# Column offsets of a graph layer's scatter sums loaded into VectorE registers eight at a time

**Profiler page.** The page is one execution under the profiler, slowest core; times in us unless marked ns, Lnnn a source line. Parts: engine busy times, 40 slices in busy tenths (PEclk is TensorE's granted clock), DMA queues, the critical chain, the costliest instruction groups (busy, mean ns, idle before and its releaser), DMA issues.

```text
span 1205.7 us, 26020 instructions
## 1 busy us (share of the span) xinstructions
PE 1046.5 (87%) x7416; PEld 745.5 (62%) x7416; DVE 877.6 (73%) x2677; ACT 633.0 (52%) x1498; POOL 859.5 (71%) x910
## 2 busy tenths in 40 slices
PE   4967787776999999999899999988999889769987
PEld 2744344444787877767676767766777656546634
DVE  8548888884688778888578888678888664363185
ACT  6977665664354366766466767557677340000033
POOL 5438777776777777777777777777777777777255
PEclk9976655566999999999989999999999999889978
DMA  6434555555777776656666656665555577866532
GB/s 212 140 118 147 176 178 173 167 166 180 201 221 196 213 207 173 175 162 172 175 175 162 171 159 169 174 182 164 161 166 163 164 205 195 195 193 179 179 33 82
DMA packets 100419, 205.70 MB, mean 171 GB/s; under 512 B 29570, under 2 KB 48336, under 8 KB 99611
## 3 DMA queue, kind: packets, MB, share of 16 engines
q1 hardware_dynamic: 74804, 146.92, 40.8%
q0 software_dynamic: 25472, 57.11, 18.8%
HBM read 171.73 MB, written 32.22 MB: 169 GB/s over the span
## 4 chain that ended last, share of the span: by engine, by line
PE 45%; DVE 16%; issue 11%; POOL 10%; DMA 6%; DVEq 5%; ACT 5%; SPq 0%; ACTq 0%; POOLq 0%
PE ps L1584 22%; PE ps L1531 10%; POOL q L780 10%; PE ps L1550 7%; DMA q<-node_table,src_g 4%; DVE big L1199 3%; DVEq L1154 3%; DVE big L1341 3%; PE ps L1534 3%; DVE q L1208 2%; DVE big L1186 2%; PE ps L1589 2%; DVE mask L1172 2%; ACT big L823 1%; DMA out_dram<-q 1%
## 5 line engine op out<-in xcount | busy, mean ns | idle before, releaser
L780 POOL DMA_INDIRECT q<-node_table,src_g x796 | 788.2, 990 | 252.2 <-issue 222.9
L1584 PE MATMUL ps<-big,q 128*128 128x298 bf16 (+2 forms) x2940 | 527.4, 300 | 8.7 <-DMA q<-product_parts 7.9
L896 ACT ACTIVATE hot_b<-iota_b,q 128x128 bf16<-128x128 bf16 x848 | 269.8, 389 | 209.0 <-PE ps L1550 208.8
L1531 PE MATMUL ps<-mask,q 128*128 128x96 f32 x1592 | 275.1, 300 | 71.7 <-DVE mask L1172 71.6
L1584 PEld LDWEIGHTS ps<-big,q 128*128 128x128 bf16 x2940 | 266.4, 99 | 110.2 <-DMA q<-product_parts 8.1
L1531 PEld LDWEIGHTS ps<-mask,q 128*128 128x128 f32 x1592 | 240.2, 211 | 119.5 <-DVE mask L1172 102.1
L1208 DVE TENSOR_SCALAR q<-iota_a,q 128x294 bf16<-128x294 f16 (+2 forms) x848 | 236.5, 322 | 40.0 <-issue 25.2
L1550 PE MATMUL ps<-q,hot_b 128*128 128x294 bf16 (+2 forms) x848 | 210.1, 332 | 45.0 <-DVE big L1199 37.2
L1199 DVE TENSOR_TENSOR big<-big,ps 128x294 f32 (+2 forms) x411 | 226.6, 551 | 21.5 <-PE ps L1550 19.8
L1186 DVE TENSOR_TENSOR big<-big,ps 128x120 f32 x398 | 110.6, 278 | 106.3 <-PE ps L1534 61.4
L1172 DVE TENSOR_TENSOR mask<-eq,q 128x384 f32<-128x384 bf16 x199 | 110.9, 558 | 96.9 <-DMA q<-node_table,src_g 62.5
(11 more groups left out here) (145 smaller groups left out, 684.2 us busy)
## 6 DMA issues: line engine op xcount, KB each, us to landing
q<-product_parts SPq DMA_DIRECT2D x245, 388.0 KB
product_parts<-big SPq DMA_DIRECT2D x24, 776.0 KB, 3.5
q<-node_table,src_g POOLq DMA_INDIRECT x796
node_table<-big SPq DMA_DIRECT2D x12, 280.0 KB, 3.0
big<-node_table SPq DMA_DIRECT2D x24, 140.0 KB
own_part<-big SPq DMA_DIRECT2D x12, 256.0 KB, 3.0
out_dram<-q SPq DMA_DIRECT2D x12, 256.0 KB, 2.0
big<-own_part SPq DMA_DIRECT2D x2, 1024.0 KB, 9.4
```

Of the source, the lines that this page charges most:

```text
L780: pool.indirect_dma_start(out=ring[:, t % R, :], out_offset=None, in_=table, in_offset=bass.IndirectOffsetOnAxis(ap=src_g[:, t:t + 1], axi ...
L896: last = nc.scalar.activation(hot_b[:, b % 2, i, :], iota_b[:, :], ACT.Abs, bias=nkey_b[:, t:t + 1])
L1531: nc.tensor.matmul(o[:, 0:MIX * W], ring[:, s + t, 0:D], mask[:, b, t, :, :], start=(t == 0), stop=(t == G - 1))
L1584: last = nc.tensor.matmul(ps[:, 3 + m, 0:n], cb[:, LEAD + P * (MIX * part + m):LEAD + P * (MIX * part + m + 1)], counts[k % 2][:, a, c0:c1 ...
```

**Timings so far.**

- median of 3 runs: 1204.6 us (1200.36 to 1207.17)
- profiled execution: 1207.5 us, span 1205.7 us
- mean granted TensorE clock: 0.891
- PE busy: 1046.5 us, 87%
- DVE busy: 877.6 us, 73%
- POOL busy: 859.5 us, 71%
- ACT busy: 633.0 us, 52%
- chain that ended last: PE 45%, DVE 16%, issue 11%, POOL 10%, DMA 6%, DVEq 5%, ACT 5%

**Computes.**

```python
h = jnp.maximum(_layernorm(x), 0.0)
H = _gelu(h @ W1.T + b1)                       # 6250 x 128
W_tar = _gelu(H[src] @ WA.T) @ WB.T            # one row of 4 per edge
cross = H[src][:, :, None] * W_tar[:, None, :] # 128 x 4 per edge
agg = _gelu(segment_sum(cross, dst))           # 6250 x 128 x 4
out_edge = einsum('ehm,em->eh', agg[dst], W_tar)
agg_node = segment_sum(out_edge, dst) / maximum(cnt, 1.0)[:, None]
out = x + _gelu(concatenate([agg_node, H], 1)) @ W2.T + b2
```

**Patch.** The offsets lie in one row of 16-bit values on partition 0. The part of each count chunk in it now begins at a multiple of eight cells, and the gather offsets follow in the same row. One load instruction fills eight registers at every eighth group (fewer at the end of a chunk), and the groups behind it take theirs from those registers. The gather and count sides share the eight load registers, from which each offset is taken over by `snap`.

```diff
+LOADED = 8
+CELL0 = {k: sum(-(-GROUPS[j] // LOADED) * LOADED for j in ORDER[:ORDER.index(k)]) for k in ORDER}
+CELLS = sum(-(-g // LOADED) * LOADED for g in GROUPS)
...
-        base_g = sb("base_g", [1, NG], i16)
-        base_c = sb("base_c", [1, CGG], i16)
+        base_c = sb("base_c", [1, CELLS + NG], i16)
+        base_g = base_c[:, CELLS:CELLS + NG]
...
-            regs_g = [nc.vector.alloc_register(f"start_g{i}") for i in range(8)]
-            regs_c = [nc.vector.alloc_register(f"start_c{i}") for i in range(4)]
+            regs = [nc.vector.alloc_register(f"start{i}") for i in range(LOADED)]
...
-            def column(reg, cell, largest):
-                v.load([reg], cell)
-                return v.snap(reg, min_val=0, max_val=largest)
+            def load_starts(starts, keys, cells, largest):
+                v.load(regs[0:len(keys)], cells)
+                for key, reg in zip(keys, regs):
+                    starts[key] = v.snap(reg, min_val=0, max_val=largest)
+
+            def load_group_starts(g):
+                n = min(LOADED, NG - g)
+                load_starts(starts_g, range(g, g + n), base_g[:, g:g + n], N - D0)
+
+            def load_count_starts(k, index):
+                n = min(LOADED, GROUPS[k] - index)
+                load_starts(starts_c, [(k, index + j) for j in range(n)],
+                            base_c[:, CELL0[k] + index:CELL0[k] + index + n], WIDE[k] - CWS[k])
...
             def prepare_gathers(slot):
                 for g in slot.gathers:
-                    starts_g[g] = column(regs_g[g % 8], base_g[:, g:g + 1], N - D0)
+                    if g % LOADED == 0:
+                        load_group_starts(g)
...
             def prepare_counts(number):
...
-                cell = GROUP0[c.chunk] + c.index
-                starts_c[c.number] = column(regs_c[c.number % 4], base_c[:, cell:cell + 1],
-                                            WIDE[c.chunk] - CWS[c.chunk])
+                if c.index % LOADED == 0:
+                    load_count_starts(c.chunk, c.index)
```

More of the change, by code:

```diff
@@ L1077, in chunk_keys @@
                 link(nc.vector.scalar_tensor_tensor(nb, s7, float(P), src, ALU.mult, ALU.subtract))
-                link(nc.vector.tensor_tensor(base_c[:, GROUP0[k]:GROUP0[k] + ng], low[0:1, :],
+                link(nc.vector.tensor_tensor(base_c[:, CELL0[k]:CELL0[k] + ng], low[0:1, :],
                                              edge_t[0:1, k:k + 1].to_broadcast([1, ng]), ALU.subtract))
@@ L1094, in gather_keys @@
                                              low_g[:, :, None].to_broadcast([P, NG, G]), ALU.subtract))
-                link(nc.vector.tensor_scalar_add(base_g[:, :], low_g[0:1, :], -float(D0)))
+                link(nc.vector.tensor_scalar_add(base_g, low_g[0:1, :], -float(D0)))
             v.wait_ge(smalls, 2 * K + 4)
@@ L1197, in add_counts @@
                 to = counts[half(k)][:, :, first_column(k):first_column(k) + WIDE[k]]
-                to = to[:, :, bass.ds(starts_c.pop(c.number), w)]
+                to = to[:, :, bass.ds(starts_c.pop((k, c.index)), w)]
                 nc.vector.tensor_tensor(to, to, ps[:, 1 + c.number % 2, 0:NT * w].rearrange("p (a w) -> p a w", w=w),
```

**Outcome.** Run time went up by 3.1%.

The changed kernel takes 1243.1 us (median of 10 runs, 1235.84 to 1246.78) against 1205.35 us for the kernel before beside it: 1.0306 times as long, 95% interval 1.028 to 1.0332. It is 38 us slower.

A forecast was written before the change was run, and what follows sets the result against it. The prediction took VectorE to pace the first stage and GpSimd's gathers to cap the gain: 1204.6 us, less 6 us of the about 7 us GpSimd could recover, gave 1199 us, range 1189 to 1206 us.

The forecast's parts named there:

- 809 loads, of which the change leaves 105: VectorE's register loads, first stage: 140 fewer at 0.28 us each save up to 39 us of queue, perhaps 25 us of stage.
- GpSimd paces the kernel, and caps the gain at about 7 us: GpSimd's gathers: of 26.2 us waiting for consumers, 19 us is ordinary gap, so its last gather gains about 7 us.
- up to 10 us more if gathers in the first stage became shorter: GpSimd, first stage: one gather takes 1.08 us there against 0.944 us overall; shorter ones could add up to 10 us.
- A faster VectorE meets GpSimd at once: First stage, 120 to 200 us: GpSimd hardly pauses between its 58 gathers, 1.38 us each, so VectorE's relief soon meets its pace.
- at worst its relief gives nothing: VectorE, first stage: if relief only makes it wait for gathers earlier, the gain is nothing.
- The strongest way to end slower: Eight-value loads ahead of masks: 2.2 us each, 50 gather-side blocks lose 0.1 us each, 1210 us; slower by over 0.5%: 0.08.

**Why the prediction was wrong.**

The prediction was 1199 us (1189 to 1206 us), from a small gain in the first stage that GpSimd would cap. Measured were 1243.1 us, 1.0306 times the kernel before (1.028 to 1.0332).

**The main cause.** A load of eight registers holds VectorE's sequencer for 1.83 us without a break, and the instructions that VectorE already has queued cover only about 0.8 us of it (194.6 us of load time less 109.3 us exposed, over 105 loads, all but seven of them of eight). VectorE then stands still, which single loads of 0.28 us hardly ever cause: load time with nothing running beneath it rose from 25.4 to 109.3 us. With the same code and two registers per load (0.51 us each) the kernel took 1209.07 us, 1.0005 times the one before; with eight single loads in a row in place of the one of eight (2.5 us a block) 1312.09 us; with the same loads of eight moved behind the work of their group 1212.78 us, 1.005 times the one before. So it is neither the kind of instruction nor the shared registers or the row, but the length of a block together with its place in the order, which sets how much work covers it. The Trainium skill, in "Perfetto Trace Analysis", sections "Sequencer-only Instruction" and "DVE / Act Engine Instruction", draws the same split: an engine instruction is pushed into a queue and the sequencer goes on, a sequencer instruction is executed by the sequencer itself. The trace agrees: instructions queued before the load run on beneath it (until 0.99 us into the load that starts at 638.16 us), and none that stands behind it starts before its end. The loss comes where VectorE has no time left to spare: in the fourth and fifth of the six stages it waited 23.4 us for gathers before and not at all after, and there 25.7 of the 33.8 us by which the last gather is late were lost.

**Step by step.**

- *809 loads, of which the change leaves 105; up to 140 x 0.28 = 39 us of queue time saved in the first stage, perhaps 25 us of the stage.* This is the term that failed. The sum counts only the loads that disappear, and gives each load of eight that stays no price beyond the 0.28 us of a single one. One takes 1.83 us: about 0.22 us for each register, plus 0.07 us for the instruction. All loads together fell from 251.6 to 194.6 us only, in the first stage from 53.9 to 37.7 us, and the stage ended 2.4 us earlier.
- *GpSimd paces the kernel, and caps the gain at about 7 us, with up to 10 us more if gathers in the first stage became shorter.* Right for the kernel before. With 801 of the 809 loads gone the last gather started at 1107.7 in place of 1119.4 us, 11.7 us earlier: from first to last gather the pauses shrank by 5.4 us and the gathers by 8.0 us. So free loads would have given about 1%. The gathers' usual gap and duration (0.30 and 0.944 us) stayed in the change.
- *A faster VectorE meets GpSimd at once; at worst its relief gives nothing.* This held for less time on VectorE, but the sum never asked how much more VectorE could bear. Its waits for gathers, 62.5 us before, fell to 16.2 us, all of it after 1010 us; in the fourth and fifth stages nothing of it was left, VectorE paced, and GpSimd waited 67.1 us for TensorE in the whole kernel in place of 26.2 us. Eights for the gather offsets alone cost 1.0055 times, for the count offsets alone 1.0033 times, and with either of them some 9 us of the wait were left in those stages; both together use it up. The reserve as the reason why the two don't add is argued from these traces; no kernel was run with only the reserve changed.
- *The strongest way to end slower: eight values cost eight times one, 2.2 us in a block ahead of a mask, for 1210 us.* The mechanism was named and the block nearly well sized (1.83 us), but given a chance of 0.08 and a price of 0.1 us per block for the 50 blocks of the gather side, where it came to 38 / 105 = 0.36 us for each block of both sides. TensorE's waits hardly grew in front of the products with masks (71.6 to 73.6 us); they grew where counting waits for VectorE's additions (37.2 to 65.8 us), on the side that the prediction left out. Nothing in the rows read showed that a load of eight costs as much as a load of one; the two assumptions stood side by side, and the sum was made with the cheap one.

**What stays open.** Some loads take longer than their number of registers accounts for (up to 3.35 us for eight, 1.2 us for one), most of them in the first stage, in both kernels. What they wait for was not tried. The gain from moving the loads was not divided either between more cover and a better place in the order. Load time with nothing running beneath it and VectorE's wait for gathers balance only roughly against the time lost: eights for the count offsets alone brought 47 us more of the first, took 28 us of the second and cost 4 us.

**What to carry to other kernels.**

Count a register load by the registers it fills, not by instructions, and compare the longest piece that the sequencer is held with the work that is queued beneath it: many short loads between engine instructions were nearly free here, the same loads in one block were not. Before merging such instructions, look in the trace at what happens to be idle beneath them; if they must be merged, put the block behind the longest queued work. A wait of this engine for another one is a reserve of so many microseconds in its stage, and small losses that each fit into it don't stay small when added.

**What the hardware showed that was not expected.**

- A TENSOR_LOAD on VectorE's sequencer took 0.28 us for one register, 0.51 us for two, 1.39 us for six and 1.83 us for eight; single loads in a row started 0.31 us apart, so eight at once save 0.66 us of 2.49 us.
- Once VectorE had no time to spare, sequencer time was paid nearly in full: with eight single loads in place of each load of eight the blocks took 260.8 in place of 194.6 us, 66 us more, and the kernel was 67 us slower.
